# Shared grid tiles across the stages of an attention and convolution kernel, with the first head's loads issued in the last image's attention

## What was changed

The tiles P, the first set of kernel tiles W5 and their semaphores are now made once, outside the stages. The first stage's grid tiles G are these P tiles, and its projection weights lie where W5 of head 0 will be. So head 0's loads can be issued before the stages meet: k with its kernels in step 5 of the last image's attention, v in step 9, q in step 13, each behind what SyncE does in that step. The third stage uses P for its XQ and QD. No arithmetic changes.

```diff
+def load_halves(sp, K, kind, h):
+    NB = K.NB
+    sp.dma_start(K.P[kind][0:HALF, :, :], dview(K.grids, ...)).then_inc(K.p_in[kind].sem, 16)
...
+def load_q(sp, K, h):
...
+def load_kernels(sp, K, kind, h):
...
 def phase_direct(nc, K):
-        wqh = sb("wqh", [128, 2, 768], f16)
-        wql = sb("wql", [128, 2, 768], f16)
+        def wq(part, kt, at=0, n=768):
+            return view(K.WS, (part * 2 + kt) * 768 + at, (1, n))
...
-        G = [sb(f"G{i}", [128, GRIDS], f32) for i in range(3)]
+        G = [K.P[kind] for kind in KIND]
...
             for i in range(ATTEND):
                 attend(NB - 1, i)
+                if beside:
+                    beside(i)
...
-                images(sp, first, body, attend)
-                for s, n in zip(g_stored, STORES):
-                    sp.wait_ge(s.sem, s.at(NB - 1, n - 1))
-                for s in pad_stored:
-                    sp.wait_ge(s.sem, s.at(0, 3 * BLK - 1))
+                def first_head(i):
+                    if i == 5:
+                        for s, n in zip(g_stored, STORES):
+                            sp.wait_ge(s.sem, s.at(NB - 1, n - 1))
+                        for s in pad_stored:
+                            sp.wait_ge(s.sem, s.at(0, 3 * BLK - 1))
+                    if i in (5, 9, 13):
+                        kind = "kvq"[(i - 5) // 4]
+                        if kind == "q":
+                            load_q(sp, K, 0)
+                        else:
+                            load_halves(sp, K, kind, 0)
+                        load_kernels(sp, K, kind, 0)
+
+                images(sp, first, body, attend, first_head)
                 for s in xr_out:
                     sp.wait_ge(s.sem, s.at(NB - 1, NCH // 2 - 1))
...
 def phase_conv(nc, K):
-                for kind in KIND:
-                    if kind == "q":
-                        load_q(0, 0, again=False)
-                    else:
-                        load_halves(kind, 0, again=False)
-                    load_kernels(0, 0, kind, again=False)
-                load_q(1, 1, again=False)
-                load_halves("v", 1)
+                load_q(sp, K, 1)
+                next_halves("v", 1)
...
             def _(pool):
-                for s in signals:
+                for s in signals + list(p_in.values()) + q_in + list(w_in[0].values()) + list(w_in[1].values()):
                     s.credit(pool)
                 for t in VT:
                     pool.memset(t[:], 1.0).then_inc(zeroed.sem, 1)
...
 def phase_out(nc, K):
-        XQ = [sb(f"XQ{i}", [128, 2, PADW * PADW], f16) for i in range(2)]
-        QD = [sb(f"QD{i}", [128, 2, CHUNK], f32) for i in range(AHEAD)]
+        XQ = [K.P[kind][:].bitcast(f16) for kind in "kv"]
...
 def build(...):
+        K.P = {k: sb(f"P{k}", [128, 2, NB * GRID], f32) for k in KIND}
+        K.WS = sb("WS", [128, 4 * 768], f16)
+        K.W5 = [{k: view(K.WS, KIND[k] * TW, (1, 2 * TW if k == "q" else TW)) for k in KIND}]
...
         phase_direct(nc, K)
```

More of the change, by code:

```diff
@@ L41 @@
 STORES = (4, 3, 3)
+KIND = {"k": 0, "v": 1, "q": 2}
+PIECES = {"k": 2, "v": 2, "q": BLK}
 SX, SW = 2.0, 8.0
@@ L120, in matmul_pairs @@
     return nc.tensor.matmul(out, wh, ml, start=False, stop=stop)
+def load_halves(sp, K, kind, h):
+    NB = K.NB
+    sp.dma_start(K.P[kind][0:HALF, :, :],
+                 dview(K.grids, (KIND[kind] * 2 * HEADS + h) * (HALF * NB * GRID),
+                       (NB * GRID, HALF), (HEADS * HALF * NB * GRID, 2), (1, NB * GRID))).then_inc(K.p_in[kind].sem, 16)
+def load_q(sp, K, h):
+    NB, odd = K.NB, h % 2
+    sp.dma_start(K.P["q"][:, odd, :], dview(K.grids, (2 * HEADS + h) * (D * POS * NB * GRID),
+                                            (NB * GRID, POS), (POS * NB * GRID, D), (1, NB * GRID)))\
+        .then_inc(K.q_in[odd].sem, 16)
+def load_kernels(sp, K, kind, h):
+    W5, w_in = K.W5[h % 2][kind], K.w_in[h % 2][kind]
+    if kind == "q":
+        for a in range(BLK):
+            sp.dma_start(W5[a * 32:(a + 1) * 32, :],
+                         dview(K.kern5, h * (32 * 2 * EROW) + (BLK - 1 - a) * 4 * D,
+                               (2 * EROW, 32), (EHALF, 4), (1, TW // 2))).then_inc(w_in.sem, 16)
+        return
+    for dx in range(2):
+        sp.dma_start(W5[dx * HALF:(dx + 1) * HALF, :],
+                     dview(K.kernh, ((KIND[kind] * 2 + dx) * HEADS + h) * (HALF * TW), (TW, HALF), (1, TW)))\
+            .then_inc(w_in.sem, 16)
 def phase_direct(nc, K):
@@ L222, in phase_direct, with images @@
         ATTEND = 2 * (NCH + 2)
-        def images(e, first, body, attend):
+        def images(e, first, body, attend, beside=None):
             first(e)
@@ L512, in first @@
                     for g in G[1:]:
-                        act.activation(g[:], view(zero, 0, (0, GRIDS)), ACT.Copy).then_inc(grids_zeroed.sem, 1)
+                        act.activation(view(g, 0, (1, GRIDS)), view(zero, 0, (0, GRIDS)), ACT.Copy).then_inc(grids_zeroed.sem, 1)
                     act.wait_ge(w_in.sem, w_in.at(0, 0))
-                    act.activation(wqh[:], ws, ACT.Copy, scale=SW).then_inc(w_high.sem, 1)
-                    act.activation(G[0][:], view(zero, 0, (0, GRIDS)), ACT.Copy).then_inc(grids_zeroed.sem, 1)
+                    act.activation(view(K.WS, 0, (768, 2), (1, 768)), ws, ACT.Copy, scale=SW).then_inc(w_high.sem, 1)
+                    act.activation(view(G[0], 0, (1, GRIDS)), view(zero, 0, (0, GRIDS)), ACT.Copy).then_inc(grids_zeroed.sem, 1)
                     root(0)
@@ L695, in first @@
                     for kt in range(2):
-                        nc.vector.scalar_tensor_tensor(wql[:, kt, :], view(RF, kt * 768, (1, 768)), SW, wqh[:, kt, :],
+                        nc.vector.scalar_tensor_tensor(wq(1, kt), view(RF, kt * 768, (1, 768)), SW, wq(0, kt),
                                                        ALU.mult, ALU.subtract).then_inc(w_low.sem, 1)
@@ L792, in project @@
                         pe.wait_ge(tv_low.sem, tv_low.at(b, (T - 1) // 2 * NG - 1))
-                    m = slice(T * 128, (T + 1) * 128)
                     for kt in range(2):
-                        ins = matmul_pairs(nc, ps(key)[:], (wqh[:, kt, m], wql[:, kt, m]),
+                        ins = matmul_pairs(nc, ps(key)[:], (wq(0, kt, T * 128, 128), wq(1, kt, T * 128, 128)),
                                            (XH[:, kt, cols(n)], XL[:, kt, cols(n)]), kt == 0, kt == 1)
@@ L818, in transpose @@
                             ins = nc.tensor.transpose(ps((kind, t, g))[:, u * 128:(u + 1) * 128],
-                                                      G[T % 3][:, (4 * g + u) * 128:(4 * g + u + 1) * 128], K.id32[:])
+                                                      view(G[T % 3], (4 * g + u) * 128, (1, 128)), K.id32[:])
                         ins.then_inc(sig.sem, 1)
@@ L953, in phase_conv @@
     PAIRS = NB // 2
-    KIND = {"k": 0, "v": 1, "q": 2}
     BLOCKS = S // BLK
@@ L968, in signal @@
             return signals[-1]
-        P = {k: sb(f"P{k}", [128, 2, NB * GRID], f32) for k in KIND}
-        W5 = [{k: sb(f"W5{k}{i}", [128, 2 * TW if k == "q" else TW], f16) for k in KIND} for i in range(2)]
+        P, W5 = K.P, K.W5
+        K.W5.append({k: sb(f"W5{k}1", [128, 2 * TW if k == "q" else TW], f16) for k in KIND})
         QF = [sb(f"QF{i}", [128, NB, NBLK], f32) for i in range(2)]
@@ L977, in phase_conv @@
         X = [{k: sb(f"X{k}{i}", [128, NB, 2, 2, SHIFTED], f16) for k in KIND} for i in range(2)]
-        p_in = {k: signal(f"p_in_{k}", 1, 16) for k in "kv"}
+        p_in, q_in, w_in = K.p_in, K.q_in, K.w_in
         shifted = {k: signal(f"shifted_{k}", 2) for k in "kv"}
-        q_in = [signal(f"q_in{i}", 1, 16) for i in range(2)]
-        PIECES = {"k": 2, "v": 2, "q": BLK}
-        w_in = [{k: signal(f"w_in_{k}{i}", PIECES[k], 16) for k in KIND} for i in range(2)]
         q_stored = [signal(f"q_stored{i}", 2, 16) for i in range(2)]
@@ L1014, in _, with next_kernels, next_q, next_halves @@
             def _(sp):
-                def load_kernels(odd, h, kind, again=True):
-                    if again:
-                        sp.wait_ge(full[kind].sem, full[kind].at(h - 2, PAIRS - 1))
-                    if kind == "q":
[L1019 to L1043, removed]
+                def next_kernels(h, kind):
+                    sp.wait_ge(full[kind].sem, full[kind].at(h - 2, PAIRS - 1))
+                    load_kernels(sp, K, kind, h)
+                def next_q(h):
+                    sp.wait_ge(split["q"].sem, split["q"].at(h - 2, 3))
+                    load_q(sp, K, h)
+                def next_halves(kind, h):
+                    sp.wait_ge(split[kind].sem, split[kind].at(h - 1, 3))
+                    load_halves(sp, K, kind, h)
                 def store(odd, h, half):
@@ L1053, in body @@
                     if following:
-                        load_halves("k", h + 1)
+                        next_halves("k", h + 1)
                         for kind in KIND:
```

(34 more changed lines are left out.)

## The program it belongs to

```python
# x: (8, 256, 64, 64) f32; 32 groups of 8 channels per kind
x = x + L0(_gn(x))                       # linear attention
x = x + L1(_gn(x))                       # 3x3 convolution with quantized operands

def L0(x):
    qkv = conv2d(x, w_qkv)                                   # 1x1, 768 channels
    agg = conv2d(conv2d(qkv, w_dw, groups=768, pad=2), w_pw, groups=96)   # 5x5, then 8x8 per head
    ms = concatenate([qkv, agg], axis=1)                     # 32 direct heads, 32 convolved heads
    q, k, v = relu(q), relu(k), v with a column of ones
    out = (q @ (k.T @ v)); out = out[:-1] / (out[-1:] + 1e-15)
    return conv2d(out, w_proj)                               # 1x1, 512 -> 256
```

## The kernel as it stood

| | |
|---|---|
| time, median of 3 runs | 3099.45 us (3088.97 to 3099.51) |
| the profiled execution | 3100.67 us, span 3098.9 us |
| PE busy | 2875.3 us, 93% of the span |
| DVE, ACT, POOL busy | 72%, 48%, 46% |
| PE busy from 1190 to 1195 us (last attention of stage one) | 5.00 of 5.00 us |
| PE busy from 1210 to 1220 us (between the stages) | 0.00 of 10.00 us, granted clock 0.58 |
| PE busy from 1220 to 1240 us (start of stage two) | 5.36 of 20.00 us, granted clock 0.59 |
| one load of P (k, v or q of a head) | 1156 KB |
| kernels of a head, for k, v and q | two of 64 KB, two of 64 KB, four of 64 KB |
| one load or store of XR | 512 KB |

### One profiled run, no edit

The page is one execution under the profiler, slowest core; times in us unless marked ns, Lnnn a source line. Parts: engine busy times, 40 slices in busy tenths (PEclk is TensorE's granted clock), DMA queues, the critical chain, the costliest instruction groups (busy, mean ns, idle before and its releaser), DMA issues. The chain is left out here.

```text
span 3098.9 us, 70753 instructions
## 1 busy us (share of the span) xinstructions
PE 2875.3 (93%) x28192; PEld 1902.3 (61%) x28192; DVE 2239.4 (72%) x3341; ACT 1476.2 (48%) x2166; POOL 1413.1 (46%) x907
## 2 busy tenths in 40 slices
PE   5999999999999996999999999999969999999999
PEld 2666565656566664777777777777744544554554
DVE  5665665657566645888898989888578777877773
ACT  5636454555545443565656565655434323332230
POOL 8423131314040403876776777766355434344340
PEclk9999999999999997999999999999979999999999
DMA  7684756666666537777777777777343433343331
GB/s 227 223 259 138 213 163 185 182 193 190 183 184 176 164 131 201 166 171 164 171 170 165 171 164 170 165 166 169 92 154 103 137 117 123 119 141 130 116 116 68
DMA packets 287995, 499.00 MB, mean 161 GB/s; under 512 B 16945, under 2 KB 192177, under 8 KB 275377
## 3 DMA queue, kind: packets, MB, share of 16 engines
q1 hardware_dynamic: 287664, 494.31, 58.0%
HBM read 268.67 MB, written 225.57 MB: 159 GB/s over the span
## 5 line engine op out<-in xcount | busy, mean ns | idle before, releaser
L1864 PE MATMUL bank<-o_XQ,o_w 128*128 128x512 f16 x2304 | 517.4, 383 | 4.2 <-POOL o_XQ L1487 3.9
L1091 POOL TENSOR_TENSOR c_Xq<-c_Pq,c_Xq 128x1088 f16<-128x1088 f32 x128 | 352.6, 2776 | 154.2 <-ACT c_Xq L1112 154.2
L1091 POOL TENSOR_TENSOR c_Xv<-c_Pv,c_Xv 128x1088 f16<-128x1088 f32 x128 | 346.6, 2738 | 128.5 <-ACT c_Xv L1112 128.5
L1864 PEld LDWEIGHTS bank<-o_XQ,o_w 128*128 128x128 f16 x2304 | 225.1, 98 | 273.8 <-issue 9.8
L415 POOL TENSOR_TENSOR d_qhl<-d_qf,d_qhl 128x512 f16<-128x512 f32 x128 | 145.6, 1159 | 368.1 <-ACT d_qhl L502 368.1
L118 PE MATMUL bank<-d_XH,d_wqh 128*128 128x512 f16 x768 | 292.8, 381 | 20.2 <-issue 10.3
L118 PE MATMUL bank<-c_W5k,c_Xk 128*128 128x128 f16 (+1 forms) x2048 | 277.2, 207 | 26.6 <-DVE c_Xk L1165 20.1
L1165 DVE TENSOR_TENSOR c_Xk<-c_Pk,c_Xk 128x1088 f16<-128x1088 f32 x128 | 298.6, 2334 | 0.1
L119 PE MATMUL bank<-d_XH,d_wql 128*128 128x512 f16 x768 | 292.8, 381 | 0.0
L120 PE MATMUL bank<-d_XL,d_wqh 128*128 128x512 f16 x768 | 292.6, 381 | 0.0
L118 PE MATMUL bank<-c_W5v,c_Xv 128*128 128x128 f16 (+1 forms) x2048 | 277.8, 207 | 14.7 <-issue 14.7
(11 more groups left out here) (183 smaller groups left out, 8320.8 us busy)
## 6 DMA issues: line engine op xcount, KB each, us to landing
grids<-d_G SPq DMA_DIRECT2D x64, 1156.0 KB, 10.1
grids<-d_G SPq DMA_DIRECT2D x16, 2312.0 KB, 11.2
c_Pk<-grids SPq DMA_DIRECT2D x32, 1156.0 KB, 8.9
c_Pv<-grids SPq DMA_DIRECT2D x32, 1156.0 KB, 8.6
c_Pq<-grids SPq DMA_DIRECT2D x32, 1156.0 KB, 10.5
d_X<-xp SPq DMA_DIRECT2D x32, 1024.0 KB, 13.0
d_XR<-xp SPq DMA_DIRECT2D x64, 512.0 KB, 4.3
x1a<-d_XR SPq DMA_DIRECT2D x64, 512.0 KB, 6.0
```

What stands on the lines that cost most here:

```text
L1091: pool.tensor_tensor(rows_of_blocks(kind, odd, i, 1), grid_rows(kind, odd, i), rows_of_blocks(kind, odd, i, 0), ALU.subtract).then_inc(spl ...
L1864: ins = nc.tensor.matmul(ps(("c", i))[:], w1[:, tap * 2 + kt, mt * 128:(mt + 1) * 128], view(XQ[par], kt * PADW * PADW + (8 * n + tap // 3 ...
```

## Expected

Both sides of the meeting of stages one and two were taken as bound by data. A loss of 16.5 us less a gain of 6.5 us made 10 us slower than 3099: 3109 us, between 3094 and 3118.

## Measured

Run time stayed within half a per cent, up by 0.47%.

The change made the kernel slower by half a per cent: 3110.73 us (3104.93 to 3118.19, median of 7) against 3094.03 us (3088.97 to 3105.37, median of 7), a ratio of 1.0047 with a 95% interval of 1.0029 to 1.0065. That is 14.5 us by the ratio (0.0047 x 3094). The two profiled executions, of which the one with the change is the slowest of its seven, differ by 17.5 us in their spans (3116.4 and 3098.9).

What follows compares the result with a forecast made beforehand.

Steps and rivals of the forecast that it cites:

- the seam: Where stages one and two meet, about 40 us of 3099; the only place the change was said to act.
- The loss: Last attention, before the stages meet: three early loads in one in-order queue cost 12 to 20 us, say 16.5.
- the gain: Start of stage two: loads already in place save 5.5 us for k and 6.5 us for v, which paces head 0.
- the 4 to 6 us for each early load: Last attention: each load with its kernels holds the queue 6.2 us, against about 2 us to spare per step.
- 2 us of slack in a step: Last attention: a step takes 5.2 us and its store lands in 2.96 us, so about 2 us to spare.
- The strongest way to the other side: Last attention: early loads share the engines' idle 0.38, only about 2 us lost, 3095 us; no separate chance given.
- The other rival: Last attention: no room for 3.98 MB more, about 19 us of transfer; raised with the experiments, no chance given.

## Looking back

### Why the prediction was right, and where its sizes were off

The main cause: each of the three early loads (k, v and q of head 0) lengthened the round trip by which the last attention goes, a chunk's store, its landing, and the load of the next chunk through the same tile. The store behind k, v or q in the one queue landed after 10.5, 10.9 and 7.8 us, where it had been 3.0 to 4.8 us, and the next chunk could be loaded only then. The stages met 22.0 us later (76.67 against 54.64 us after the first load of x into the exchange tiles in the last attention), and the second stage, which found its data in place, gave back 4.2 us. With the early loads kept and the round trip taken away (the last image's x held in a resident tile) the kernel took 3082.94 us, 0.3% less than the kernel before; with the shared tiles alone, and the loads where they had been, 3090.43 us, the same as before within the interval.

- The direction was forecast rightly, slower and within half a per cent, 10 us; measured were 14.5 us by the ratio of 1.0047. The forecast said that both sides of the seam are bound by data and that one side loses more than the other gains. That held. That the 3109 us forecast lie so near the 3110.73 us measured is in part luck: the 10 us were added to 3099 us, the median of three executions, and over seven the kernel before took 3094.03 us. The loss and the gain were both mis-sized, and both to the same side.
- The loss was put at 16.5 us, with 12 to 20 as its bounds, and was 22.0. The term that was mis-sized is the 4 to 6 us for each early load, taken as 6.2 us of the queue less some of 2 us of slack in a step. It measured 7.3 us on average (22.0 / 3): the three steps with an early load, from one chunk's load to the next, took 13.06, 13.31 and 12.43 us (1179.01 to 1192.07, 1197.68 to 1210.99 and 1216.47 to 1228.90), where the kernel before took 5.24, 5.19 and 5.44; that is 7.8, 8.1 and 7.0 us more, and the steps between gave back 0.9. VectorE's adds of chunks 3, 5 and 7 came 6.7, 15.1 and 22.3 us later than before (1189.71, 1200.11 and 1211.15 became 1196.44, 1215.23 and 1233.44). Both parts of the term were off. The slack was taken as a step less the landing of the store (5.2 - 2.96), but the load behind it has to land too, which took 4.4 us (1192.07 to 1196.44); before, the add of chunk 3 followed its load by 5.6 us (1184.08 to 1189.71), so that 1.3 us were to spare, and for chunks 6 and 7 none, since VectorE waited 2.24 and 4.42 us for them even before. And the store behind k was 7.5 us late (10.49 - 2.96) and not 6.2, which is the distance of two landings in a queue full of such loads. Behind a load of x under way, k and v landed 11.0 and 11.3 us after their issue, where k with none ahead had taken 8.17 at the start of stage two. Transfer times, issue to landing, of the k and v loads in the last attention:

```profile
DMA to landing us min/median/max: 11.0/11.1/11.3
```

- The gain was put at 6.5 us, and at the place that it was read from it was: GpSimd's first split of v came 10.56 us behind the meeting (1238.00 to 1248.56) and not 16.99 (1215.71 to 1232.70), 6.4 us sooner. By the first store of the convolved q 5.5 us were left of that (39.09 against 44.58 us behind the meeting), by the end of head 1 only 4.2. The other two kernels with all three loads early bear that out: 85.82 us from the meeting to there with x resident and 85.57 with the loads in ScalarE's queue, against 89.68 before. So more was gained at one engine's start than came out two heads later. Where the other 2 us go was not isolated; VectorE's wait for v of head 1 grew from 2.88 to 7.04 us, since that load is issued only when GpSimd has split v of head 0, and lands 9 us later as before.
- The strongest way to the other side was that the early loads would share the transfer engines with the chunks rather than queue ahead of them, with 2 us lost and 3095 us. That is not what the change did: the store behind k's load landed after 10.5 us. The order was then taken away by issuing the early loads from ScalarE's queue, and the kernel took 3095.64 us, a ratio of 1.0018 to the kernel before. That this is the rival's figure is luck: its 3095 us stood for 4 us less than the kernel before, and the run was 0.2% slower. Sharing cost far more than 2 us, since the stages still met 12.0 us late and a chunk's store took up to 9.1 us beside a load of q in the other queue.
- The other rival, that the transfer engines had no room for 3.98 MB more, is refuted: they moved 198 GB/s in the last attention before, 194 with the change, and 298 with x resident, in less time than the kernel before needed.
- On order in a queue, the Trainium skill's "DMA: Bandwidth & Descriptors", section "Queues, rings and completion order", states that each transfer engine takes descriptors in ring order. This trace agrees: the store issued 2.0 us behind k's load (1179.56 and 1181.58) landed 10.5 us after its issue, against 2.96 us with no such load ahead.

### What to carry to other kernels

A share of 0.6 on the transfer engines does not say what a stretch can bear: look first whether it holds a chain in which a store's landing releases the next load. Here every load put into such a chain delayed it by 7 to 8 us, once for each. Count the slack of the chain over the whole round trip, the store's landing and the load's. Break the chain first (more buffers, or a tile that is idle then): with x resident the stages met sooner than before in spite of the same early loads, and the loss of 14.5 us became a gain of 9. About 4 us of that gain lie behind the meeting, where the early loads act; the rest may be the resident x's own, which was not run alone. Another issuing queue takes away the order but not the sharing: here it saved about half of the delay.

### What the runs showed of the hardware that was not expected

A store of 512 KB landed 2.96 us after its issue when the last load of x had been issued 2.3 us ahead of it, 5.2 us when that was 0.4 us, and 8.3 and 9.1 us when, besides, a load of 1156 KB that another engine had issued into another queue was under way (part of the 9.1 may have another cause). And the transfer engines were busier with the change than before (share 0.69 against 0.60) while they moved fewer bytes per microsecond (194 against 198 GB/s), where the same bytes without the round trip went at 298 GB/s at a share of 0.98. So neither the share nor the rate told whether there was room.
